# One core, a four-layer graph network: the addition of the leaky halves moves to TensorE, the layer norm of the heads' output moves off GpSimd, the third layer's turns come a step sooner, and the tiles stand in another order

## The diff under test

Five things change.

1. The order of the tiles: the slots of tiles 0 to 15 were 2, 3, 4, 5, 5, 6, 7, 8, 13, 7, 6, 5, 5, 4, 4, 3 and are now 2, 3, 4, 4, 5, 5, 6, 7, 13, 8, 7, 6, 5, 5, 4, 3. Their sum is 87 in both.
2. In the heads GpSimd's addition of the two leaky halves (`add_leaky`) goes; TensorE multiplies both halves, one after the other, into the same accumulation, and the own rows are turned ahead of the projections of the same step.
3. In unit 2 GpSimd's subtraction of the mean goes; ScalarE squares with the mean as bias and sums the squares with `accum_out`, in 8 instructions for one, VectorE's reduction of the squares goes, and the shift is put into ScalarE's scaling as bias. For the last 3 tiles (`LATE`) VectorE does that scaling, and the last step of the following norm.
4. In unit 3 the own rows are turned one step sooner, the projection, the norm, its turn and the halves come one step sooner after the tile, and the order within TensorE's and ScalarE's loops is changed.
5. VectorE's `norm` is split in `row_mean`, `variance` and `end_norm`, so that they can be called at different places.

```diff
 BY_RANK = [13, 8, 7, 7, 6, 6, 5, 5, 5, 5, 4, 4, 4, 3, 3, 2]
-PLACE_OF = [8, 7, 6, 9, 5, 10, 3, 4, 11, 12, 2, 13, 14, 1, 15, 0]
+PLACE_OF = [8, 9, 7, 10, 6, 11, 4, 5, 12, 13, 2, 3, 14, 1, 15, 0]
 SLOTS = [BY_RANK[PLACE_OF.index(t)] for t in range(NT)]
...
 NRB = 4
+
+LATE = 3
 ROWBUF = [max(SLOTS[i::NRB]) * RW * B for i in range(NRB)]
...
 TURN_OF = {(0, t): t for t in range(NT)}
-for m in range(-1, NT + 10):
-    for what, t in (("own", m + 1), ("next", m - 6)):
+for m in range(-2, NT + 10):
+    for what, t in (("next", m - 5), ("own", m + 2)):
         if 0 <= t < NT:
...
                             if u == 3:
-                                store_halves(3, m - 7)
+                                store_halves(3, m - 6)
...
-                def add_leaky(j):
-
-                    pool.wait_ge(z_out, j + 1)
-                    pool.tensor_tensor(zA[:, j % 2, :], zA[:, j % 2, :], zB[:, j % 2, :], ALU.add).then_inc(z_added, 1)
-
                 def finish2(m):
-                    t = m - 3
-                    if 0 <= t < NT:
-                        pool.wait_ge(z_mean, t + 1)
-                        pool.tensor_tensor(bd(no[:, t % 4, :]), bd(no[:, t % 4, :]),
-                                           over_d(ln[:, 0, (t % 2) * B:(t % 2 + 1) * B], B), ALU.subtract)\
-                            .then_inc(z_centred, 1)
                     t = m - 5
...
                         for m in range(NT * HEADS + 10):
-                            if 0 <= m - 7 < NT * HEADS:
-                                add_leaky(m - 7)
                             if heads_job(m - 4):
...
                             if u == 3:
-                                centre(3, m - 4)
+                                centre(3, m - 3)
                             if u in (2, 3):
...
                         act.activation(stats[:, 3, v], sd[:, v], ACT.Exp, scale=-0.5).then_inc(sd_made, 1)
-                        if l < 3:
+                        if l < 3 and not (l == 2 and s - 1 >= NT - LATE):
                             act.wait_ge(sd_made, n + 1)
...
                 for m in range(NT + 10):
-                    weigh(2, m - 1, 0)
+                    t = m - 2
+                    if 0 <= t < NT:
+                        act.wait_ge(chunk_summed, last_chunk(2, t) + 1)
+                        if t >= 4:
+                            act.wait_ge(x1_added, t - 3)
+                        act.activation(no[:, t % 4, :], bank(t % 2), ACT.Relu, scale=0.8).then_inc(o_relu, 1)
                     t = m - 4
...
                         act.activation(ln[:, 1, v], ln[:, 3, v], ACT.Exp, scale=-0.5).then_inc(z_rooted, 1)
-                        act.wait_ge(z_rooted, t + 1)
+                    weigh(2, m - 1, 0)
+                    if 0 <= t < NT - LATE:
+                        act.wait_ge(z_shift, t + 1)
                         for b in range(B):
                             part, i = no[:, t % 4, b * D:(b + 1) * D], (t % 2) * B + b
-                            ins = act.activation(part, part, ACT.Copy, scale=ln[:, 1, i:i + 1])
+                            ins = act.activation(part, part, ACT.Identity, scale=ln[:, 1, i:i + 1],
+                                                 bias=nshift[:, i:i + 1])
                         ins.then_inc(o_scaled, 1)
...
                     if 0 <= t < NT:
-                        act.wait_ge(z_centred, t + 1)
-                        if t >= 2:
-                            act.wait_ge(z_var, t - 1)
-                        act.activation(na[:, t % 2, :], no[:, t % 4, :], ACT.Square).then_inc(z_squared, 1)
+                        act.wait_ge(z_mean, t + 1)
+                        for b in range(B):
+                            i = (t % 2) * B + b
+                            ins = act.activation(na[:, t % 2, b * D:(b + 1) * D], no[:, t % 4, b * D:(b + 1) * D], ACT.Square,
+                                                 bias=ln[:, 0, i:i + 1], accum_out=ln[:, 2, i:i + 1])
+                        ins.then_inc(z_var, 1)
                     norm(2, m - 6)
-                    t = m - 2
-                    if 0 <= t < NT:
-                        act.wait_ge(chunk_summed, last_chunk(2, t) + 1)
-                        if t >= 4:
-                            act.wait_ge(x1_added, t - 3)
-                        act.activation(no[:, t % 4, :], bank(t % 2), ACT.Relu, scale=0.8).then_inc(o_relu, 1)
                     exp(2, m)
-                for m in range(-1, NT + 10):
-                    if 0 <= m + 1 < NT:
-                        if m + 1 >= 2:
-                            act.wait_ge(q_made, 3 * NT + m)
-                        take_turned(hTo[:, (m + 1) % 2, :])
+                for m in range(-2, NT + 10):
                     weigh(3, m - 1, 0)
-                    norm(3, m - 4)
                     t = m - 2
...
                         act.activation(aT[:, t % 2, :], bank(0), ACT.Copy).then_inc(aggT_made, 1)
-                    if 0 <= m - 6 < NT:
-                        if m - 6 >= 2:
-                            act.wait_ge(half_projected, 2 * (NT + m - 6 - 1))
-                        take_turned(hT3[:, (m - 6) % 2, :])
-                    halves(3, m - 7, (0, 1))
+                    norm(3, m - 3)
+                    s = m - 5
+                    if 0 <= s < NT:
+                        if s >= 2:
+                            act.wait_ge(half_projected, 2 * (NT + s - 1))
+                        take_turned(hT3[:, s % 2, :])
+                    halves(3, m - 6, (0, 1))
+                    if 0 <= m + 2 < NT:
+                        if m + 2 >= 2:
+                            act.wait_ge(q_made, 3 * NT + m + 1)
+                        take_turned(hTo[:, m % 2, :])
                     exp(3, m)
...
-                    pe.wait_ge(z_added, j + 1)
+                    pe.wait_ge(z_out, j + 1)
                     h = j % HEADS
...
                     for q in range(4):
-                        mm = pe.matmul(bank(1)[:, q * P:(q + 1) * P], zA[:, j % 2, q * P:(q + 1) * P],
-                                       blocks(WoB[:, h, :, :]), start=(h == 0 and q == 0),
-                                       stop=(h == HEADS - 1 and q == 3))
+                        for z in (zA, zB):
+                            mm = pe.matmul(bank(1)[:, q * P:(q + 1) * P], z[:, j % 2, q * P:(q + 1) * P],
+                                           blocks(WoB[:, h, :, :]), start=(h == 0 and q == 0 and z is zA),
+                                           stop=(h == HEADS - 1 and q == 3 and z is zB))
                     mm.then_inc(wo_summed, 1)
...
                         add_up(1, *heads_job(m - 5))
+                    if (m + 2) % HEADS == 0 and (m + 2) // HEADS < NT:
+                        t = (m + 2) // HEADS
+                        pe.wait_ge(self_loaded[t % NRB], 16 * ((NT + t) // NRB + 1))
+                        if t >= 1:
+                            pe.wait_ge(q_used, 2 * (t - 1) + 1)
+                        turn(bank(4), rows_of(1, t)[:, 0, :]).then_inc(own_turned, 1)
                     if 0 <= m - 6 < NT * HEADS:
...
                         back_to_rows(m - 7)
-                    if (m + 2) % HEADS == 0 and (m + 2) // HEADS < NT:
-                        t = (m + 2) // HEADS
-                        pe.wait_ge(self_loaded[t % NRB], 16 * ((NT + t) // NRB + 1))
-                        if t >= 1:
-                            pe.wait_ge(q_used, 2 * (t - 1) + 1)
-                        turn(bank(4), rows_of(1, t)[:, 0, :]).then_inc(own_turned, 1)
...
-                for m in range(-1, NT + 10):
-                    t = m - 3
+                for m in range(-2, NT + 10):
+                    t = m + 1
+                    if 0 <= t < NT:
+                        pe.wait_ge(turn_freed, TURN_OF["own", t] + 1)
+                        if t >= 2:
+                            pe.wait_ge(q_used, 3 * NT + t - 1)
+                        for q in range(4):
+                            mm = pe.matmul(bank(4 + t % 2)[:, q * P:(q + 1) * P], hTo[:, t % 2, q * P:(q + 1) * P],
+                                           blocks(MB[:, HEADS, :, :]), start=True, stop=True)
+                        mm.then_inc(q_made, 1)
+                    if 0 <= m - 5 < NT:
+                        pe.wait_ge(h_made, 2 * NT + m - 5 + 1)
+                        turn_in_ring(norm_rows(3, m - 5))
+                    if 0 <= m - 6 < NT:
+                        pe.wait_ge(turn_freed, TURN_OF["next", m - 6] + 1)
+                        for q in range(2):
+                            half(3, m - 6, q, hT3[:, (m - 6) % 2, :])
+                    t = m + 2
+                    if 0 <= t < NT:
+                        pe.wait_ge(self_loaded[t % NRB], 16 * ((3 * NT + t) // NRB + 1))
+                        turn_in_ring(rows_of(3, t)[:, 0, :])
+                    t = m - 2
                     if 0 <= t < NT:
...
                         mm.then_inc(z_made, 1)
-                    t = m + 1
-                    if 0 <= t < NT:
```

(67 more changed lines are left out.)

## The computation

```python
h = jnp.maximum(_layernorm(x), 0.0); x = x + L0(h, adj)   # GAT with additive scores, batch norm, elu
h = jnp.maximum(_layernorm(x), 0.0); x = x + L1(h, adj)   # 4 heads, then an output attention
h = jnp.maximum(_layernorm(x), 0.0); x = x + L2(h, adj)   # q.k scores, leaky relu 0.01
h = jnp.maximum(_layernorm(x), 0.0); x = x + L3(h, adj)   # additive scores, relu
...
# L1:
out_h = _gat_layer(h, mask, bh)          # scores h.h, softmax over the neighbours, weighted sum
z = leaky_relu(cat, negative_slope=0.2)
h2 = einsum('bnk,dk->bnd', z, Wo)
out2 = _gat_layer(h2, mask, bo)
z2 = leaky_relu(out2, negative_slope=0.2)
out = (z2 - mean(z2)) * rsqrt(var(z2) + 1e-5) * gamma + beta
```

## Where the time went without the edit

| what | value |
|---|---|
| median of 3 runs | 1559.11 us (1558.41 to 1561.33) |
| the profiled execution | 1559.02 us, span 1557.2 us, granted clock 0.841 |
| busy share of the span | VectorE 80%, GpSimd 65%, TensorE 59%, ScalarE 51% |
| chain that ended last | VectorE 53%, GpSimd 19%, issue 10%, ScalarE 6%, TensorE 6%, DMA 4% |

### One profiled run, no edit

One profiled execution on the slowest core, in us unless ns is written; L12 is line 12 of the kernel. 1 busy time (PEld: TensorE's weight loads), 2 busy tenths in 40 slices (PEclk: granted clock), 3 DMA queues, 4 the chain that ended last, 5 costly groups with the idle time before them and its releaser, 6 DMA issues.

```text
span 1557.2 us, 15741 instructions
## 1 busy us (share of the span) xinstructions
PE 921.7 (59%) x4155; PEld 616.8 (40%) x4155; DVE 1252.0 (80%) x1592; ACT 791.9 (51%) x2666; POOL 1014.2 (65%) x965
## 2 busy tenths in 40 slices
PE   1137564761678676468788856567515546656581
PEld 0014332320456565357676622222205546642230
DVE  7889586996899999999999449989857996856461
ACT  2025444667165565355767824457683565652230
POOL 2132388621898897659898868877547875448881
PEclk9999886985799999879999987787757787878796
DMA  9951477421222231101120044523115633247665
GB/s 340 227 206 60 121 205 194 144 70 59 87 58 83 68 101 48 48 7 41 42 61 28 15 142 142 142 88 108 35 44 180 180 114 108 69 140 209 183 202 146
DMA packets 101571, 176.83 MB, mean 114 GB/s; under 512 B 47489, under 2 KB 56225, under 8 KB 99425
## 3 DMA queue, kind: packets, MB, share of 16 engines
q0 software_dynamic: 31472, 102.93, 22.7%
q1 hardware_dynamic: 67280, 72.13, 14.8%
q10 hardware_dynamic: 2720, 0.68, 0.2%
HBM read 145.78 MB, written 34.10 MB: 116 GB/s over the span
## 4 chain that ended last, share of the span: by engine, by line
DVE 53%; POOL 19%; issue 10%; ACT 6%; PE 6%; DMA 4%; DVEq 0%; POOLq 0%; ACTq 0%; SPq 0%
DVE big L1783 14%; DVE big L1775 11%; POOL big L693 10%; POOL big L720 5%; ACT big L993 3%; DVE big L1779 3%; DVE big L1724 2%; PE PS L1358 2%; DVE big L1667 2%; DVE big L1603 2%; DVE big L1729 1%; DMA big<-in_adj 1%; DVE big L1767 1%; PE PS L1339 1%; DVE stats L1700 1%
## 5 line engine op out<-in xcount | busy, mean ns | idle before, releaser
L993 ACT ACTIVATE big<-big 128x64 f32<-128x64 f32 x1496 | 371.1, 339 | 155.1 <-DVE big L1740 144.3
L720 POOL TENSOR_TENSOR big<-big 128x512 f32<-128x512 f32 x373 | 377.5, 1043 | 70.2 <-DVE big L1740 65.9
L1358 PE MATMUL PS<-ident,big 128*128 128x128 f32 x1740 | 246.0, 305 | 143.8 <-ACT big L1102 64.1
L1783 DVE TENSOR_REDUCE big<-big 128x32 f32<-128x2048 f32 (+4 forms) x126 | 297.6, 2362 | 4.3
L1358 PEld LDWEIGHTS PS<-ident,big 128*128 128x128 f32 x1740 | 226.9, 160 | 160.3 <-ACT big L1102 68.7
L1339 PE MATMUL PS<-big,ident 128*128 128x512 f32 x348 | 190.7, 707 | 119.8 <-ACT big L993 75.7
L693 POOL DMA_INDIRECT big<-tab,SI x142 | 179.2, 1262 | 75.5 <-issue 40.6
L1775 DVE TENSOR_TENSOR big<-big,PS 128x2048 f32<-128x2048 f32 (+4 forms) x84 | 198.5, 2363 | 18.2 <-PE PS L1370 15.3
L693 POOL DMA_INDIRECT big<-h_rows,SI x142 | 137.5, 969 | 51.2 <-issue 27.9
L1339 PEld LDWEIGHTS PS<-big,ident 128*128 128x128 f32 x348 | 76.3, 227 | 224.1 <-issue 201.7
L1355 PE MATMUL PS<-big,ident 128*128 128x512 f32 x174 | 113.5, 818 | 64.6 <-POOL big L720 64.6
(11 more groups left out here) (181 smaller groups left out, 1628.5 us busy)
## 6 DMA issues: line engine op xcount, KB each, us to landing
big<-in_adj SPq DMA_DIRECT2D x16, 1024.0 KB, 6.1
tab<-big SPq DMA_DIRECT2D x64, 132.0 KB, 1.8
big<-tab SPq DMA_DIRECT2D x32, 264.0 KB, 3.6
h_rows<-big SPq DMA_DIRECT2D x32, 256.0 KB, 2.0
big<-h_rows SPq DMA_DIRECT2D x32, 256.0 KB, 2.8
big<-in_x SPq DMA_DIRECT2D x16, 256.0 KB, 5.2
big<-xs SPq DMA_DIRECT2D x4, 1024.0 KB, 9.0
h_table<-big SPq DMA_DIRECT2D x16, 256.0 KB, 2.0
```

Source lines behind the costliest of these rows:

```text
L720: ins = pool.tensor_tensor(bd(wbuf[:, i % NWB, j, :]), bd(rows[:, k + j, :]), over_d(S[:, h, k + j, :], B), ALU.mult)
L993: ins = act.activation(to, row, ACT.Copy, scale=S[:, h, k + j, b:b + 1])
L1358: mm = pe.matmul(to[:, q * P:(q + 1) * P], wbuf[:, i % NWB, k, q * P:(q + 1) * P], ident[:, :], start=(first and q == 0), stop=(last and q ...
L1783: run(dve.tensor_reduce(scores(u, t)[:, h, k:k + n, :].rearrange("p k b -> p (k b)"), bd(prod[:, 0:n * E]), AX.X, ALU.add))
```

## Measured

Run time went down by 2.8%.

The changed kernel takes 1517.03 us, the median of 4 runs (1514.85 to 1518.37), against 1558.76 us before: a ratio of 0.9724 with a 95% interval of 0.971 to 0.9739: 42 us less by the medians, 43 by the ratio.

The account below looks back on a forecast made before the run. VectorE was taken to bound the heads, with another limit in each changed place. Terms of 8 - 17 - 13 = -22 us, cut to -20 for possible new waits from ScalarE's squares, gave 1539 us, range 1519 to 1559.

Parts of the forecast that it names:

- lies off the path: Heads: removing GpSimd's addition frees 1.28 us a job, which gains nothing as long as VectorE leads.
- the 8 us: Heads: loss because TensorE, its product by Wo doubled, becomes the limit in the last tiles and first ones with few slots.
- the heads' term: Heads: a net loss of 8 us, from TensorE's doubled product by Wo, entered as +8 in the sum.
- The loss of 43 us: Heads: TensorE sets the pace in tiles of 5 slots or less, some 40 jobs at 1.08 us; kernel 1572 us.
- 17 us forecast: Unit 2: total gain from the dropped reduction, less small new operations, plus a shorter end of the unit.
- the 11 us that were counted: Unit 2: gain from VectorE losing a 512-element reduction in each of 16 tiles, 0.69 us each.
- the 3 us for small new operations: Unit 2: small new operations take back 3 us of the 11 us gained by dropping the reduction.
- estimated at 9 us: Unit 2's end: gain from fewer hops and no eight-part ScalarE scaling in the last tiles before the next unit starts.
- the ring: Unit 3: sum, projection, own turn, copy, weighing and next copy; TensorE's sums wait 64.1 us; an earlier own turn opens it.
- The forecast was 13 us: Unit 3: gain of 7 us in the tiles and 6 us for the end, which has a step less.
- counted as nothing: Whole kernel: the new order of tiles leaves the slots as they were and gains nothing.
- its terms for units 2 and 3: Units 2 and 3: gains of 17 us and 13 us.

## Afterwards

### Why the prediction was right in direction and wrong in size

**The heads: the step that failed.** The prediction said that taking away GpSimd's addition of 1.28 us a job lies off the path as long as VectorE leads, and that TensorE, with the product by Wo doubled, would cost 8 us. VectorE did lead, and that is why the addition was on the path: it held VectorE's own instructions. In the heads VectorE's three small instructions with both operands in SBUF took 53.3 us, while undisturbed each of the three groups of 16 takes 5.4 us. One of them, 128 x 224 elements, lasted 11.78 us while GpSimd ran eleven instructions without a gap, and lasts 0.39 us when GpSimd is idle. After the change GpSimd has caught up and waits for VectorE in the heads, 103.1 us for 11.9 before, so it is more often idle when these instructions come. The three groups took 32.9 us and the heads 503.4 us instead of 520.8. This is the largest single cause of the measured gain of 43 us: with the addition taken away alone, the whole kernel took 1539.78 us, a ratio of 0.9896, or 16 us, the groups 34.3 us and the heads 506.7 us. With the whole change but a useless addition given back to GpSimd, the three groups stood at 52.6 us and the heads at 524.7 us, although nothing waited for its result. The sign of the heads' term was wrong: -17.4 us for +8.

**TensorE's price was about half of the 8 us.** The doubled product doubled (from 61.8 us for 57 jobs to 113.7 for 57.6), and TensorE was busy 90.20 us of 100 at 700 us. The price shows at the last tile: ScalarE waited 12.0 us for TensorE's product by Wo in the last 103 us of the heads, for 6.3 in the last 105 before, and VectorE's wait for the last exponentials, which ScalarE makes, rose from 3.27 to 7.21 us. The wait goes with the doubled product: it was 6.97 us with the addition alone taken away and 6.73 with the useless addition given back, but 3.86 with the order of tiles alone. From VectorE's last instruction to the last row written by the heads it took 26.6 us, against 26.9 before; that the hop through GpSimd, now gone, made up for the longer product there was not tried. The loss of 43 us, named as the strongest way to the other side, did not come.

**Unit 2: 17 us forecast, 12.6 measured.** With its edits alone the unit went from 261.7 to 249.7 us, and with the whole change to 249.1. The reduction that went had taken the 11 us that were counted. The term that was mis-sized is the 3 us for small new operations: the new shift alone took 14.6 us, of which one instruction of 8 elements a partition made 8.68, held until eight GpSimd instructions were done. Against this the mask's addition fell from 19.4 to 11.2 us and VectorE's wait for GpSimd's scaling from 11.6 to 2.3. What the shorter end of the unit gave, estimated at 9 us, was not read apart.

**Unit 3: the ring opened, and gave less.** TensorE's sums waited for a copy by ScalarE, in a ring of steps that the earlier turn of the own rows was to open. The forecast was 13 us; the unit went from 219.4 to 213.6 us, and with its edits alone to 214.1. The ring was read rightly: ScalarE's wait for turned rows fell from 69.6 to 13.4 us. But its wait for VectorE's weights rose from 4.5 to 46.7 us: VectorE stood right behind as the next limit. The prediction took VectorE's 64.49 busy us of the last 100 and laid most of the rest to the end of the unit; in the 100 us before these VectorE was busy 94.32. The 64.1 us of idle time read ahead of the sums was no measure of what could be won.

**The order of tiles was counted as nothing and gave 13 us.** With the order alone the kernel took 1544.11 us, a ratio of 0.9917: 5.3 us less in unit 0, 3.1 in the heads, 3.3 and 3.0 in units 2 and 3. The step that failed is that equal slots in sum mean equal time. The forecast had the direction right by its terms for units 2 and 3, which came, though smaller. More than half of the gain, 22 of the 41 us that the stretches sum to, came in the heads, for which a loss had been put down, and in unit 0, for which nothing had.

**What stays open.** The four parts, each alone, gave 16, 13, 14.5 and 7 us by their ratios, together 51, and the whole change 43: they overlap, by about 8 us, with an uncertainty of 2 to 4 us on each part. The overlap lies in unit 3 as far as the stretches show: against 219.4 us before it was 0.6 us shorter with GpSimd's addition taken away alone, 3.0 with the order, 5.4 with unit 2's edits and 5.3 with its own, together 14.3, and with all 5.8. Why edits to unit 2 shorten unit 3 wasn't settled, nor by which waits a smoother order of slots wins in every unit. A candidate in unit 3 is TensorE's granted clock: the same 860 instructions kept TensorE busy 132.5 us at a mean clock of 0.80 before, 127.4 us at 0.83 with unit 2's edits alone, and 136.4 us at 0.76 after the whole change. No run parts this from the rest. The own rows turned sooner in the heads weren't tried alone; with the addition's 14.1 us and the order's 3.1, the heads' 17.4 us leave 0.2 for them.

### What to carry to other kernels

Work on GpSimd isn't free because VectorE is the busy engine. Look at the mean time of VectorE's small instructions with two operands in SBUF, against their least, and look at single ones in the timeline. Where the mean is several times the least, taking GpSimd instructions away can shorten VectorE itself, though not one for one: here 82 us of additions gave back 19 us of VectorE's time. For a new instruction of that kind on VectorE beside a busy GpSimd count more than its least time, however small it is. And idle time ahead of one engine's instructions is worth only the distance to the next limit, which is read from the other engines' busy time in the same stretch.

### What the runs showed of the hardware

- A VectorE instruction with both operands in SBUF was held through eleven GpSimd instructions in a row (11.78 us, of which its own work is 0.39), and not for one of them (1.04 us) only. With a wait between GpSimd's weighings the same instruction took 0.52 us amid a run of them; where an addition and a weighing still followed each other without a wait, another was held 2.44 us.
- VectorE's multiplications with one operand in PSUM and the reductions behind them showed no such hold: 2363 and 2362 ns in the mean, with GpSimd's additions and without.
- A VectorE instruction of 8 elements a partition, 168 ns in the median, took 8.68 us once for this reason, and 912 ns in the mean of 16.
